# First attention: a third bank for the shifted scores, and a bank shared between scores and transposes

## The chip, the cores and the metric

The kernel runs on one core of one Trainium2 chip. The metric is the device time of one launch in microseconds (us), lower is better. TensorE is called PE here, VectorE DVE, ScalarE ACT, GpSimd POOL and SyncE SP.

## The reference

Two layers on 8 batches of 512 tokens of width 128. Each layer normalises its input and adds an attention and a mixture of experts to it. The change touches only the attention of the first layer, which has 16 heads of width 8:

```python
qkv = (x @ w_qkv).reshape(b, s, 3, N_HEADS, HEAD_DIM)
q, k, v = jnp.moveaxis(qkv, 2, 0)
scores = jnp.einsum('bqhd,bkhd->bhqk', q, k) * SCALE
attn = jax.nn.softmax(scores, axis=-1)
out = jnp.einsum('bhqk,bkhd->bqhd', attn, v).reshape(b, s, d)
return out @ w_proj + b_proj
```

## The kernel before, in words

The program has three parts that run one after the other: `prepare_and_mix` (normalisation, projections and the first mixture of experts), `attend` (the first attention), and `second_layer`. Only `attend` is changed.

`attend` works through 8 batches `b`. A batch has two **octets** of 8 heads (`o` = 0, 1), an octet has 8 **steps** (`s`), and a step is a **quad**: four heads against 128 keys and 512 queries each. The softmax needs the maximum of each row of scores before the exponential, so every quad is computed twice:

- `score` (PE): four matmuls of 32 rows, one per head, that use the four row groups of the array, each into a bank of its own. They hold the leading parts of queries and keys in bf16.
- `maxima` (DVE): one reduction of 512 columns per head, out of that bank.
- when the 32 units of an octet are reduced, `split_maxima` (DVE), `transpose_maxima` (PE), `keep_maxima` (ACT) and a DMA (SP) put the negated maxima as two extra rows beside the queries.
- `shifted` (PE): the exact scores minus the maximum, one matmul of 74 rows per head in bf16, each into a bank.
- `exponentiate` (ACT): one exponential per head out of that bank into `probs`, which has room for two quads.
- `values` (PE): four float32 matmuls of the quad's `probs` with the values, side by side in four column groups, added over four steps in one bank, `o_bank`.
- after four steps: `keep_products` (ACT) copies `o_bank` out, `transpose_products` (PE) turns it, `normalize` (DVE) divides by the sum. Once per batch also `transpose_attention` (PE), `keep_attention` (ACT), `project` (PE) and `add_input` (DVE).

The first round of scores runs three quads (`LEAD = 3`) ahead, into the next octet. There are eight PSUM banks: before, two for shifted scores (`E_RING`), four for scores (`S_RING`), `o_bank`, and `misc`, into which all transposes and the projection go.

The order is written out by hand: `octet` of each engine issues its own instructions, each engine runs its list in order, and semaphores join them. `s_full` and `s_free` count scores written and reduced, `e_full` and `exp_done` shifted scores written and exponentiated, `av_done` finished `values`; `ot_full`, `ot_free`, `mt_free`, `at_full`, `at_free`, `pj_full` and `xt_free` guard `misc`. PE's order in a step before is: `score` of a quad three ahead, `shifted` of heads 0 and 1, `values` of the step before, `shifted` of heads 2 and 3, and after that a transpose or the projection if one is due.

The matmuls of `score`, `shifted`, `values` and `project` all carry the line of the helper `mm` (L1050), and are told apart by their operands: `lead` for `score`, `qs,ks` for `shifted`, `probs,vw` for `values`, `wproj,attT` for `project`. L1096 are float32 transposes, L1103 that of the maxima.

## Time and profile before

| what | value |
|---|---|
| median of three runs | 1060.21 us (1059.63 to 1060.72) |
| profiled execution, own time | 1058.19 us |
| its span, first to last instruction | 1056.5 us |
| mean granted PE clock | 0.934 |
| PE busy | 869.3 us, 82% |
| DVE busy | 823.3 us, 78% |
| ACT busy | 680.4 us, 64% |
| POOL busy | 415.1 us, 39% |

The shares are means over three parts with different limits. The first attention lies between 282 and 699 us. The busy time of a pipelined PE says little on how near it is to its limit. The distance between the starts of instructions, which the timeline shows, says more, and a wait is best read from what the waiting instruction was released by.

### The profile page before, as it was taken

Reading aid. Unit: us, or ns where it says so; the run is one execution under the profiler, and the core shown is the slowest. Engines: PE = TensorE matmul, PEld = TensorE weight load, DVE = VectorE, ACT = ScalarE, POOL = GpSimd, SP = SyncE. Lnnn points to the kernel's source line nnn. Section 1 sums busy time; section 2 is a strip of 40 time slices with the busy share of each in tenths; the row PEclk is TensorE's granted clock in tenths of the full one; section 3 lists DMA queues with packets and bytes.
Section 4 is the critical chain, followed back from the end, with each engine's and each line's share of the span. In section 5 each row is a group of like instructions: output and inputs, shape, how many; then the busy total and the mean of one; then the engine's idle time right before and its main releaser. Section 6 shows DMA issues by size and latency. Waiting matters only on the chain. (4 is left out here: it accounts for less than half of the span.)

```text
span 1056.5 us, 16753 instructions
## 1 busy us (share of the span) xinstructions
PE 869.3 (82%) x4904; PEld 482.8 (46%) x4904; DVE 823.3 (78%) x1880; ACT 680.4 (64%) x1473; POOL 415.1 (39%) x349
## 2 busy tenths in 40 slices
PE   3899999998599999998999999859897986978502
PEld 1677777775222222222222222126665875866401
DVE  6676666768888888888888888338869979987896
ACT  4788778875167777777777777746353776675220
POOL 4487878777250000000000000000177750778885
PEclk9799999999789999999999999969998998998855
DMA  4554542272263434332332330000012432554223
GB/s 151 116 115 116 116 111 75 59 145 72 91 169 63 83 62 80 65 81 64 72 66 66 67 67 2 1 19 1 6 48 81 113 109 52 114 100 75 33 26 98
DMA packets 98386, 80.57 MB, mean 76 GB/s; under 512 B 9650, under 2 KB 94720, under 8 KB 98048
## 3 DMA queue, kind: packets, MB, share of 16 engines
q1 hardware_dynamic: 87040, 71.17, 28.0%
q0 software_dynamic: 11264, 8.43, 4.6%
q8 instruction: 37, 0.61, 0.2%
q14 instruction: 45, 0.37, 0.1%
HBM read 46.13 MB, written 32.85 MB: 75 GB/s over the span
## 5 line engine op out<-in xcount | busy, mean ns | idle before, releaser
L1009 ACT ACTIVATE probs<-banks 128x512 f32<-128x512 f32 x512 | 278.3, 598 | 111.8 <-PE banks L1050 111.7
L931 DVE TENSOR_REDUCE mx<-banks 128x1 f32<-128x512 f32 x480 | 298.1, 682 | 58.1 <-PE banks L1050 57.3
L1050 PE MATMUL banks<-qs,ks 74*128 74x512 bf16 x512 | 166.8, 389 | 14.4 <-ACT probs L1009 4.8
L1433 POOL DMA_INDIRECT x_all<-ys,index x64 | 119.7, 1870 | 63.9 <-DMA ys<-yg 39.0
L566 ACT ACTIVATE w<-banks,C 128x128 f32<-128x128 f32 x384 | 109.6, 374 | 50.5 <-PE banks L646 46.3
L1050 PE MATMUL banks<-probs,vw 128*32 128x512 f32 x1024 | 137.1, 608 | 4.6 <-ACT oT L1015 2.2
L1050 PEld LDWEIGHTS banks<-qs,ks 74*128 74x128 bf16 x512 | 37.1, 96 | 177.7 <-ACT probs L1009 165.6
L900 POOL COPY vw<-v_all 128x512 f32<-128x512 f32 (+1 forms) x8 | 4.9, 611 | 283.5 <-PE banks L1050 280.4
L1418 POOL DMA_INDIRECT xs<-rows,index x64 | 74.6, 1166 | 82.4 <-DVE gate_hi L1547 63.6
L334 POOL TENSOR_TENSOR w<-w 128x512 f32<-128x512 f32 x64 | 81.9, 1280 | 53.8 <-ACT w L566 44.9
L1948 PE MATMUL banks<-w,hid 128*128 (+1 forms) x616 | 80.7, 287 | 21.8 <-ACT hid L1821 21.7
L1948 PEld LDWEIGHTS banks<-w,hid 128*128 128x128 f32 x616 | 75.9, 201 | 31.1 <-issue 30.1
L1050 PE MATMUL banks<-lead 32*128 32x512 bf16 x480 | 66.3, 394 | 22.4 <-DVE mx L931 19.9
L424 DVE TENSOR_TENSOR w<-banks,C 128x512 f32<-128x512 f32 x64 | 43.9, 686 | 19.1 <-PE banks L646 18.9
L437 DVE SCALAR_TENSOR_TENSOR x_all<-banks,C,x_all 128x128 f32<-128x128 f32 x128 | 44.8, 350 | 15.5 <-PE banks L646 12.1
L646 PE MATMUL banks<-W_high,hT_high 128*128 128x512 f32 x96 | 44.9, 468 | 7.2 <-DVE hT_low L454 5.4
L1050 PEld LDWEIGHTS banks<-lead 32*128 32x128 bf16 x480 | 16.7, 91 | 73.9 <-DVE mx L931 60.9
L315 POOL TENSOR_TENSOR w<-w 128x256 f32<-128x256 f32 x64 | 46.9, 733 | 5.0
L1948 PE MATMUL banks<-w,xgT 128*128 x180 | 45.6, 397 | 3.3 <-ACT xgT L1804 2.1
L1798 ACT ACTIVATE hid<-banks 128x1024 f32<-128x1024 f32 x16 | 16.3, 1024 | 48.3 <-PE banks L1948 48.3
L646 PE MATMUL banks<-W_high,x_high 128*128 128x512 f32 x96 | 45.7, 476 | 0.0
L339 POOL TENSOR_TENSOR w<-w 128x512 f32<-128x512 f32 x32 | 40.9, 1279 | 6.5 <-DVE w L424 2.2
(240 smaller groups left out, 1656.0 us busy)
## 6 DMA issues: line engine op xcount, KB each, us to landing
ks<-qk_parts SPq DMA_DIRECT2D x48, 192.0 KB
qs<-qk_parts SPq DMA_DIRECT2D x144, 64.0 KB
leading<-lead SPq DMA_DIRECT2D x64, 128.0 KB, 2.4
lead<-leading SPq DMA_DIRECT2D x32, 256.0 KB, 3.0
qk_parts<-lead SPq DMA_DIRECT2D x48, 128.0 KB, 2.4
xs<-zrow SPq DMA_DIRECT2D x10, 580.5 KB, 7.6
xg<-xs SPq DMA_DIRECT2D x22, 258.0 KB, 3.5
ys<-yg SPq DMA_DIRECT2D x22, 256.0 KB, 2.3
```

The costliest lines, as they stand in the source:

```text
L315: pool.tensor_tensor(to[i % 2], a[:, 0:2 * P], a[:, 2 * P:4 * P], ALU.add).then_inc(done, 1)
L334: pool.tensor_tensor(a[0], a[0], a[1], ALU.add).then_inc(summed, 1)
L424: v.tensor_tensor(part[g % JOBS_HELD][:, k * GW:(k + 1) * GW].rearrange("p (e d) -> p e d", d=P), e_bank[n % RING].rearrange("p (e d) -> p ...
L437: ins = v.scalar_tensor_tensor(x, e_bank[n % RING][:, e * P:(e + 1) * P], c[:, e:e + 1], x, ALU.mult, ALU.add)
L566: last = act.activation(part[g % JOBS_HELD][:, k * GW + e * P:k * GW + (e + 1) * P], e_bank[n % RING][:, e * P:(e + 1) * P], ACT.Copy, sca ...
L646: return nc.tensor.matmul(out, lhsT, rhs, start=start, stop=stop)
L931: v.tensor_reduce(mx[:, o, at:at + 1], s_bank[slot(S_RING, par, o, u)], AX.X, ALU.max).then_inc(s_free, 1)
L1009: act.activation(probs[:, s % 2, j, :], e_bank[slot(E_RING, par, o, s * QUAD + j)], ACT.Exp, scale=SCALE).then_inc(exp_done, 1)
L1050: return nc.tensor.matmul(out, lhsT, rhs, start=start, stop=stop)
L1418: pool.indirect_dma_start(xs[h][:, :], bass.IndirectOffsetOnAxis(index[:, h, c, k:k + 1], 0), rows[:, h * HTILE + k, :], None).then_inc(sc ...
L1433: pool.indirect_dma_start(x_all[:, i * P:(i + 1) * P], None, ys[h][:, :], bass.IndirectOffsetOnAxis(index[:, h, c, k:k + 1], 0), compute_o ...
L1948: return nc.tensor.matmul(o, lhsT, rhs, start=start, stop=stop)
```

## The change

It does five things in `attend`.

1. `E_RING` goes from 2 to 3. The eighth bank for it is found by giving up `misc` as a bank of its own: `misc` is now `s_bank[0]`, the bank in which head 0 of every score quad lands. As 128 units are no multiple of 3, `readers` gets a rule for the place where the ring starts anew every four octets.
2. PE's order in a step becomes: `shifted` 0 and 1, `score`, `shifted` 2 and 3, the transpose or projection if one is due, `values` of the step before.
3. The shared bank is guarded on both sides. Before a transpose or projection PE waits until DVE has reduced head 0 of the quad just scored (`taken`, on `s_free`). Before the next `score` it waits for whoever reads the bank: `ot_free` (steps 2 and 7), `at_free` (step 3), `xt_free` (step 4), `mt_free` (step 6).
4. DVE's `normalize` and `add_input` go one step earlier and stand between head 2 and head 3 of a quad (before: after head 1). ACT's two copies of `misc` stand after a whole quad of exponentials, one step earlier. `shifted` 0 and 1 wait for `exp_done` once in place of twice.
5. At the start two quads are scored ahead instead of three, and the second step of the first octet catches up with two. The clearing of `mhl` goes from DVE to POOL, the bf16 identity from DVE to ACT.

```diff
-    E_RING, S_RING = 2, 4
+    E_RING, S_RING = 3, 4
     e_bank = [banks[:, i, :] for i in range(E_RING)]
     s_bank = [banks[:, E_RING + i, :] for i in range(S_RING)]
-    o_bank, misc = banks[:, 6, :], banks[:, 7, :]
+    o_bank, misc = banks[:, E_RING + S_RING, :], s_bank[0]
 
...
+        at = (2 * par + o) * UNITS + u
+        back = ring if at >= ring else at + 4 * UNITS - max(i for i in range(4 * UNITS) if i % ring == at % ring)
+        return (2 * b + o) * UNITS + (u - back + 1)
+
+    def ahead(s, begin):
+
+        if begin and s < STEPS - LEAD:
+            return [(1, q) for q in ((2,), (3, 4), (5,), (6,), (7,))[s]]
+        return [(1, s + LEAD) if s < STEPS - LEAD else (2, s + LEAD - STEPS)]
 
...
         def _(v):
-            v.memset(mhl[:, :, 2:4, :], 0.0)
-            v.tensor_copy(identb[:, :], ident[:, :]).then_inc(filled, 1)
...
-                        elif more2:
-                            maxima(b + 1, 1 - pb, o, s + LEAD - STEPS, js)
-                        if js[0] == 0:
-                            if s == 2 and not begin:
-                                normalize(b - 1 + o, 3 if o == 0 else 1)
-                            if o == 0 and not begin and s == 4:
-                                add_input(b - 1)
-                            if s == 7:
-                                normalize(b, 2 * o)
+                    quads = ahead(s, begin)
+                    for c, (k, q) in enumerate(quads):
+                        for js in ((0, 1, 2), (3,)):
+                            if k == 1 and more1:
+                                maxima(b + o, (pb + o) % 2, 1 - o, q, js)
+                            if k == 2 and more2:
+                                maxima(b + 1, 1 - pb, o, q, js)
+                            if c == len(quads) - 1 and js[0] == 0:
+                                if s == 1 and not begin:
+                                    normalize(b - 1 + o, 3 if o == 0 else 1)
+                                if o == 0 and not begin and s == 3:
+                                    add_input(b - 1)
+                                if s == 6:
+                                    normalize(b, 2 * o)
...
             def octet(b, pb, o, more1, more2):
                 begin = isinstance(b, int) and b == 0 and o == 0
                 for s in range(STEPS):
-                    exponentiate(b, pb, o, s, (0, 1))
-                    if s == 3 and o == 0 and not begin:
+                    exponentiate(b, pb, o, s, range(QUAD))
+                    if s == 2 and o == 0 and not begin:
                         keep_attention(b - 1)
-                    if s == 6 and more1:
+                    if s == 5 and more1:
                         keep_maxima(b + o, 1 - o)
-                    exponentiate(b, pb, o, s, (2, 3))
                     if s == 0 and not begin:
                         keep_products(b - 1 + o, 3 if o == 0 else 1)
                     if s == 4:
...
                 t = s % NT
+                if js[0] == 0:
+                    ge(pe, exp_done, readers(E_RING, par, o, b, s * QUAD + 1))
                 for j in js:
                     h = o * OCT + s // NT * QUAD + j
-                    ge(pe, exp_done, readers(E_RING, b, o, s * QUAD + j))
+                    if j > 1:
+                        ge(pe, exp_done, readers(E_RING, par, o, b, s * QUAD + j))
                     mm(e_bank[slot(E_RING, par, o, s * QUAD + j)], ks[0:ROWS + 2, par, h, t * P:(t + 1) * P], qs[0:ROWS + 2, par, h, :]).then_inc(e_full, 1)
...
-            pe.wait_ge(filled, 1)
+            pe.wait_ge(filled, 2)
 
             def first():
                 transpose_maxima(0, 0, mt_free, 0)
-                for s in range(LEAD):
+                pe.wait_ge(mt_free, 1)
+                for s in range(LEAD - 1):
                     score(0, 0, 1, s)
 
             def octet(b, pb, o, more1, more2):
                 begin = isinstance(b, int) and b == 0 and o == 0
...
-                    if s < STEPS - LEAD:
-                        if more1:
-                            score(b + o, (pb + o) % 2, 1 - o, s + LEAD)
-                    elif more2:
-                        score(b + 1, 1 - pb, o, s + LEAD - STEPS)
-                    for js in ((0, 1), (2, 3)):
-                        shifted(b, pb, o, s, js)
-
-                        if js[0] == 0:
-                            if s > 0:
-                                values(b, pb, o, s - 1)
-                            elif not begin:
-                                values(b - 1 + o, (pb + 1 + o) % 2, 1 - o, STEPS - 1)
+                    shifted(b, pb, o, s, (0, 1))
+                    if s == 2 and not begin:
+                        ge(pe, ot_free, 2 * n)
+                    if s == 3 and o == 0 and not begin:
+                        ge(pe, at_free, b)
+                    if s == 4 and o == 0 and not begin:
+                        ge(pe, xt_free, b)
+                    if s == 6 and more1:
+                        ge(pe, mt_free, n + 2)
+                    if s == 7:
+                        ge(pe, ot_free, 2 * n + 1)
+                    taken = None
+                    for k, q in ahead(s, begin):
+                        if k == 1 and more1:
+                            taken = score(b + o, (pb + o) % 2, 1 - o, q)
+                        if k == 2 and more2:
+                            taken = score(b + 1, 1 - pb, o, q)
+                    shifted(b, pb, o, s, (2, 3))
+                    if taken is not None and (s in (5, 6) or not begin and s in ((1, 2, 3) if o == 0 else (1,))):
+                        ge(pe, s_free, taken)
 
                     if s == 1 and not begin:
                         transpose_products(b - 1 + o, 3 if o == 0 else 1, ot_free, 2 * n - 1)
@@ -1163,6 +1183,11 @@
                             transpose_products(b, 2 * o, mt_free, n + 2)
                         else:
                             transpose_products(b, 2 * o, ot_free, 2 * n)
+
+                    if s > 0:
+                        values(b, pb, o, s - 1)
+                    elif not begin:
+                        values(b - 1 + o, (pb + 1 + o) % 2, 1 - o, STEPS - 1)
 
```

PE, second octet of the first batch, step 1 before. `lead` rows are `score`, `qs,ks` rows `shifted`, `probs,vw` rows `values`, `ident,oT` the transposes of the products:

```order
L1050 MATMUL banks<-lead 128x512 [waits s_free]
L1050 MATMUL banks<-lead 128x512 x2
L1050 MATMUL banks<-lead 128x512 [waits s_free]
L1050 MATMUL banks<-qs,ks 128x512 [waits exp_done] x2
L1050 MATMUL banks<-probs,vw 32x512 [waits exp_done,o_kept]
L1050 MATMUL banks<-probs,vw 32x512 x3
L1050 MATMUL banks<-qs,ks 128x512 [waits exp_done] x2
L1096 MATMUL banks<-ident,oT 128x128 [waits o_kept,ot_free]
L1096 MATMUL banks<-ident,oT 128x128 x3
```

The same step in the changed program:

```order
L1058 MATMUL banks<-qs,ks 128x512 [waits exp_done]
L1058 MATMUL banks<-qs,ks 128x512
L1058 MATMUL banks<-lead 128x512 [waits s_free]
L1058 MATMUL banks<-lead 128x512 x2
L1058 MATMUL banks<-lead 128x512 [waits s_free]
L1058 MATMUL banks<-qs,ks 128x512 [waits exp_done] x2
L1108 MATMUL banks<-ident,oT 128x128 [waits o_kept,ot_free,s_free]
L1108 MATMUL banks<-ident,oT 128x128 x3
L1058 MATMUL banks<-probs,vw 32x512 [waits exp_done,o_kept]
L1058 MATMUL banks<-probs,vw 32x512 x3
```

The transposes stood after `values` and the second pair of `shifted`; now they stand ahead of `values`, with `s_free` among their waits, and the `score` behind them waits for `ot_free` as well.

DVE, the same octet, from its first maximum on: L931 is a maximum, L948 and L952 are `normalize`, before:

```order
L931 TENSOR_REDUCE mx<-banks 128x1 [waits m_split,s_full]
L931 TENSOR_REDUCE mx<-banks 128x1 [waits s_full] x9
L948 RECIPROCAL rden<-banks 128x16 [waits ot_full]
L952 TENSOR_TENSOR att<-banks,rden 128x4x32 [waits rden_ready]
L931 TENSOR_REDUCE mx<-banks 128x1 [waits s_full] x12
```

And now (L938 a maximum, L955 and L959 `normalize`):

```order
L938 TENSOR_REDUCE mx<-banks 128x1 [waits m_split,s_full]
L938 TENSOR_REDUCE mx<-banks 128x1 [waits s_full] x6
L955 RECIPROCAL rden<-banks 128x16 [waits ot_full]
L959 TENSOR_TENSOR att<-banks,rden 128x4x32 [waits rden_ready]
L938 TENSOR_REDUCE mx<-banks 128x1 [waits s_full] x12
```

`normalize` has 7 maxima of its octet's list ahead of it where it had 10: it stands one step earlier, before the last head of a quad.

## Rows read from the trace of the kernel before

**Rows 1.** Page, busy time and share of the span.
```profile
PE 869.3 (82%) x4904; PEld 482.8 (46%) x4904; DVE 823.3 (78%) x1880; ACT 680.4 (64%) x1473; POOL 415.1 (39%) x349
```

**Rows 2.** Windows, a stretch inside the attention; PEclk is the granted clock.
```profile
482.00:533.00 51.00, 46.08 (x287) 13.01 (x286) 42.34 (x77) 36.96 (x72) 0.61 (x1) 1.00 0.31 69
```

**Rows 3.** Waits, 300 to 700 us: us in total, times, longest.
```profile
PEld banks L1050 <- ACT probs L1009: 161.8, 286, 1.6
ACT probs L1009 <- PE banks L1050: 101.7, 193, 2.0
```

**Rows 4.** Page, costliest groups: busy, mean ns, idle before and releaser.
```profile
L1009 ACT ACTIVATE probs<-banks 128x512 f32<-128x512 f32 x512 | 278.3, 598 | 111.8 <-PE banks L1050 111.7
```

**Rows 5.** Timeline, last octet (no scores): start, us, engine, what.
```profile
675.95 2.17 ACT L1009 ACTIVATE probs<-banks 128x512 f32<-128x512 f32 x4 [0.72 <-PE banks L1050]
677.08 0.10 PEld L1050 LDWEIGHTS banks<-qs,ks 74*128 74x128 bf16 x1 [0.39 <-ACT probs L1009]
677.40 1.07 PE L1050 MATMUL banks<-probs,vw 128*32 128x512 f32 x8
678.40 0.60 PE L1050 MATMUL banks<-qs,ks 74*128 74x512 bf16 x2
678.83 1.68 ACT L1009 ACTIVATE probs<-banks 128x512 f32<-128x512 f32 x3 [0.72 <-PE banks L1050]
```

**Rows 6.** Timeline of PE, first octet of batch 1.
```profile
345.42 0.61 PE L1050 MATMUL banks<-qs,ks 74*128 74x512 bf16 x2
345.86 0.60 PE L1096 MATMUL banks<-ident,oT 128*128 128x128 f32 x4
346.40 0.39 PE L1050 MATMUL banks<-lead 32*128 32x512 bf16 x4
...
349.85 0.39 PE L1050 MATMUL banks<-lead 32*128 32x512 bf16 x1 [0.17 <-DVE mx L931]
350.17 0.61 PE L1050 MATMUL banks<-qs,ks 74*128 74x512 bf16 x2
350.70 1.06 PE L1050 MATMUL banks<-probs,vw 128*32 128x512 f32 x8
...
352.31 1.13 PE L1050 MATMUL banks<-wproj,attT 128*128 128x128 f32 x8
353.37 0.40 PE L1050 MATMUL banks<-lead 32*128 32x512 bf16 x4
```

**Rows 7.** Timeline of DVE, the same octet.
```profile
348.02 0.25 DVE L948 RECIPROCAL rden<-banks 128x16 f32<-128x16 f32 x1
...
348.51 3.67 DVE L931 TENSOR_REDUCE mx<-banks 128x1 f32<-128x512 f32 x6
353.80 1.29 DVE L931 TENSOR_REDUCE mx<-banks 128x1 f32<-128x512 f32 x2 [1.61 <-PE banks L1050]
355.00 0.68 DVE L958 TENSOR_TENSOR x_all<-banks,x_all 128x512 f32<-128x512 f32 x1
355.60 1.28 DVE L931 TENSOR_REDUCE mx<-banks 128x1 f32<-128x512 f32 x2
...
357.24 5.05 DVE L931 TENSOR_REDUCE mx<-banks 128x1 f32<-128x512 f32 x8
```

**Rows 8.** Timeline of PE, the maxima's transposes: first octet of batches 0 and 7.
```profile
309.16 0.22 PE L1103 MATMUL banks<-identb,mhl 128*128 128x128 bf16 x1
...
661.37 0.22 PE L1103 MATMUL banks<-identb,mhl 128*128 128x128 bf16 x1
```

**Rows 9.** Timeline, beginning of the attention.
```profile
283.16 10.23 DVE L931 TENSOR_REDUCE mx<-banks 128x1 f32<-128x512 f32 x16 [0.98 <-PE banks L1050]
...
295.24 1.84 PE L1050 MATMUL banks<-probs,vw 128*32 128x512 f32 x8
```

**Rows 10.** Timeline of PE, `values` in the last steps of the attention.
```profile
662.81 1.06 PE L1050 MATMUL banks<-probs,vw 128*32 128x512 f32 x8
...
691.67 1.07 PE L1050 MATMUL banks<-probs,vw 128*32 128x512 f32 x8 [0.96 <-ACT probs L1009]
```

More of the change, by code:

```diff
@@ L848, in slot, with readers @@
         return ((2 * par + o) * UNITS + u) % ring
-    def readers(ring, b, o, u):
-        return (2 * b + o) * UNITS + u - ring + 1
+    def readers(ring, par, o, b, u):
+        at = (2 * par + o) * UNITS + u
[5 more added lines that the diff above has]
+        return [(1, s + LEAD) if s < STEPS - LEAD else (2, s + LEAD - STEPS)]
     def rounds(eng, first, octet, last):
@@ L908, in first @@
             def first():
+                pool.memset(mhl[:, :, 2:4, :], 0.0).then_inc(filled, 1)
                 spread(0, 0)
@@ L978, in octet @@
                 for s in range(STEPS):
-                    for js in ((0, 1), (2, 3)):
-                        if s < STEPS - LEAD:
-                            if more1:
-                                maxima(b + o, (pb + o) % 2, 1 - o, s + LEAD, js)
-                        elif more2:
-                            maxima(b + 1, 1 - pb, o, s + LEAD - STEPS, js)
-                        if js[0] == 0:
-                            if s == 2 and not begin:
-                                normalize(b - 1 + o, 3 if o == 0 else 1)
-                            if o == 0 and not begin and s == 4:
-                                add_input(b - 1)
-                            if s == 7:
-                                normalize(b, 2 * o)
+                    quads = ahead(s, begin)
[12 more added lines that the diff above has]
+                                    normalize(b, 2 * o)
                     if s == STEPS - LEAD - 1 and more1:
@@ L1043, in last @@
                 keep_attention(NB - 1)
+            act.activation(identb[:, :], ident[:, :], ACT.Copy).then_inc(filled, 1)
             rounds(act, lambda: keep_maxima(0, 0), octet, last)
@@ L1064, in score @@
                     if j in (0, QUAD - 1):
-                        ge(pe, s_free, readers(S_RING, b, o, max(u, s * QUAD + QUAD - 2)))
+                        ge(pe, s_free, readers(S_RING, par, o, b, max(u, s * QUAD + QUAD - 2)))
                     mm(s_bank[slot(S_RING, par, o, u)], ql[g, par, quad, t * P:(t + 1) * P], kl[g, par, quad, :]).then_inc(s_full, 1)
+                return (2 * b + o) * UNITS + s * QUAD + 1
             def shifted(b, par, o, s, js):
@@ L1120, in project @@
                 last.then_inc(pj_full, 1)
-            pe.wait_ge(filled, 1)
+            pe.wait_ge(filled, 2)
             def first():
                 transpose_maxima(0, 0, mt_free, 0)
-                for s in range(LEAD):
+                pe.wait_ge(mt_free, 1)
+                for s in range(LEAD - 1):
                     score(0, 0, 1, s)
@@ L1132, in octet @@
                 for s in range(STEPS):
-                    if s < STEPS - LEAD:
-                        if more1:
-                            score(b + o, (pb + o) % 2, 1 - o, s + LEAD)
-                    elif more2:
-                        score(b + 1, 1 - pb, o, s + LEAD - STEPS)
-                    for js in ((0, 1), (2, 3)):
-                        shifted(b, pb, o, s, js)
-                        if js[0] == 0:
-                            if s > 0:
-                                values(b, pb, o, s - 1)
-                            elif not begin:
-                                values(b - 1 + o, (pb + 1 + o) % 2, 1 - o, STEPS - 1)
+                    shifted(b, pb, o, s, (0, 1))
[18 more added lines that the diff above has]
+                        ge(pe, s_free, taken)
                     if s == 1 and not begin:
```

## The prediction

> **What bounds the kernel now.** I read the page first, then the windows and waits of the attention, then its timeline engine by engine. In the page no engine is full: DVE is busy 78% of the span and ACT 64% [rows 1]. In 51 us of the attention DVE works 42.3 and ACT 37.0, at a granted clock of 1.00 [rows 2], so clock and transfers (a share of 0.31) aren't the limit there. The waits are mutual: PE waits for ACT's exponentials, ACT for PE [rows 3, 4]. That is a ring of waits, not a full engine.
>
> The last octet, without scores, shows the ring alone [rows 5]: PE's `values` 677.40, `shifted` 2 at 678.40, ACT starts 0.43 later at 678.83. The period from 675.95 to 678.83 is 2.88 us: two exponentials (half of 2.17 = 1.08), 0.05 to the released `shifted` (675.95 + 1.08 to 677.08), 0.32 to `values` (677.40), 1.00 for `values`, 0.43 to ACT. With two banks `shifted` 3 of a step needs the exponential of head 1 of the same step, and `values` stands between the pairs. ACT idles 0.72 of each 2.88.
>
> Sizes, all at full clock [rows 6]: four concurrent `score` occupy PE for 0.32 (349.85 to 350.17), a `shifted` pair ahead of `values` 0.53, another pair 0.44 (345.42 to 345.86), four transposes 0.54, the projection 1.06. So PE needs 0.32 + 0.53 + 1.00 + 0.44 = 2.3 a plain step. DVE [rows 7]: 3.67 for 6 maxima, that is 0.62 each with overlap, 2.48 a quad; `normalize` 0.49 (348.02 to 348.51); `add_input` 0.60; splitting the maxima 0.36 (355.60 + 1.28 to 357.24). `score` to DVE's start is 0.43 (353.37 to 353.80). ACT: 4 x 0.54 = 2.17.
>
> From the maxima's transposes of batch 0 to those of batch 7 pass 661.37 - 309.16 = 352.2 us, 50.3 a batch [rows 8]. A batch is 16 steps, so 3.15 a step, between the ring's 2.88 and more where transposes or DVE come in.
>
> **The change, loop by loop.** The edit of the ring and of PE's order are one answer. `shifted` 0 and 1 need only head 2 of the step before; `shifted` 2 its head 3; `shifted` 3 head 0 of the same step. The new ring is: exponential 0.54, 0.05, 0.32 to `values`, 1.00, 0.43 = 2.34 in place of 2.88. ACT (2.17) and PE (2.3) are under it, DVE (2.48) is over it. What is late next is DVE, with PE in a second ring: the `score` of head 3 waits for DVE's last maximum of the quad before. End of that maximum, 0.06 to the score (348.51 + two maxima, 1.28, to 349.85), 0.32, 0.53, `values` 1.00, `shifted` pair 0.44, `score` to DVE 0.43, the quad 2.48: 5.26 for two steps, 2.63 each. This ring is in the old order as well, hidden under 2.88.
>
> **The shared bank.** A use of it waits until DVE has reduced head 0 (0.62 + 0.06 after the quad's start), and the next `score` for its reader. I walk an octet with these sizes. Times are from `score` of step 0, which finds DVE ending its quad at 0.24.
> Step 0: `score` 3 at 0.30, second pair 0.62, `values` 1.15, first pair 2.15.
> Step 1: `score` 2.59, DVE starts 3.01, transposes 3.72, `values` 4.26, first pair 5.26; DVE divides at 4.87, and bank and divided products are free at 5.44.
> Step 2: `score` 5.70. The guard is passed with 0.26 to spare.
> With attention transposes and projection (first octet of a batch) the next scores are at 8.78, 12.38, 14.76, 17.98, 21.06, and the next octet at 23.72. In it ACT's copy ends near 8.4 and `add_input` near 11.8, both ahead of PE. Without them (second octet): 8.33, 10.95, 13.58, 16.55, 19.63, and 22.29. What sets the longer steps is PE's own transposes and projection, and DVE's head 0 in steps 3, 5 and 6; the reader guards bind nowhere. A batch takes 23.7 + 22.3 = 46.0 in place of 50.3.
>
> Seven batches' distance [rows 8]: 7 x 4.3 = 30.2 us. This is nearly the whole answer.
>
> **Beginning.** DVE reduces 16 units in 10.23, 0.64 each, before steady steps, and PE is at half rate (`values` 1.84) [rows 9]. Two quads are now ahead and the first exponentials start some 5 us earlier, but the same 8 quads have to pass DVE from 283.2 on, and they end no sooner than 8 x 2.48 later, near 303. With DVE idle 0.9 before the fourth quad, 1.4 before the sixth and some tenths elsewhere (PE is busy with half-rate `values`) I get the maxima's transposes at 307.2 in place of 309.16: 2 us. Between 0 and 5. The moved clearing and identity are run while PE would wait for DVE anyway, and at most 0.5 us.
>
> **End.** Before, last maxima's transposes to last `values`: 691.67 - 661.37 = 30.3 [rows 8, 10]. Now ten steps without scores: five at 2.34; three with transposes (0.54 more, 0.1 of it hidden) at 2.8; two in which ACT's copy of the products makes ACT the longest, about 2.66. That is 25.4, plus 1.2 around them: 26.6. I leave 0.5 for DVE's statistics that stand ahead of `normalize` there. Gain 3.2. The tail after it is the same.
>
> SP's transfer of the maxima has its copy at step 5 as before and its user at the next octet, over 5 us later by the walk; POOL's spreading of the values waits for `values` of two octets before. Both hidden.
>
> **Sum.** 2.0 + 30.2 + 3.2 = 35.4. The profiled execution took 1058.2, so 1022.8; it lies 2.0 below the median of the runs, so the median comes to 1024.8. I forecast **1025**.
>
> Bounds. What the trace of before doesn't show is how exactly engines meet when nothing but DVE has slack: hand-overs, and waits on several semaphores in front of one matmul. No gain in hand-overs would be less than zero, and in the best case DVE never idles: per batch 64 x 0.62 + 4 x 0.49 + 2 x 0.36 + 0.6 = 43.0, 7.3 less than before. On the other side each 0.1 us more in a step's ring costs 11 us over 112 steps. I take the walk as it is, since its delays reproduce the old ring's 2.88.
>
> The Trainium skill, Trace Analysis (Optimizing Tensor Performance, Matmuls), speaks against the shared bank: independent groups should rotate through different PSUM banks, so that reading one out overlaps with the next group. By that rule each of the seven uses per batch would stand in line; the rival on the shared bank below is that case. The trace shows no shared bank, so no row bears it out.
>
> **Rivals.**
> - *Smaller gain.* The ring with DVE closes later than walked, by 0.15 us a step: in rows 6 and 7 PE's start and DVE's idle 1.61 show that they rarely meet well. 112 x 0.15 = 17: about **1042**. For it: no slack is left in the second ring. Against it: its delays are measured ones. 19%.
> - *DVE full.* If PE arrives in time everywhere, 51 us for seven batches, and 1004 with both ends; half-way to it is **1014**. Against it: 2.63 > 2.48 with the order given. 9%.
> - *Slower, by the shared bank.* PE stands at the next `score` until DVE has divided, the second `shifted` pair stands behind it, ACT starves and `values` comes late, so DVE's next quad as well. It decides from 4.3 / 7 = 0.62 us per use on; at 1.0 us per use a batch loses 7.0 and gains 4.3: +2.7 x 7 = 19, less 5 for both ends: **1074**. Against it: the guards have 0.2 to 0.5 us in hand, and `normalize` stands as late as it can without holding PE. 5%.
> - *Clock.* If PE fell to half rate in part of the attention (`values` 1.84 for 1.06), steps would be 4 us. At a seventh of the steps that eats 20 us: 1045. The granted clock is 1.00 now, with more idle PE than after [rows 2]. 3%. The Trainium skill, TensorE: Matmul & The Clock Gate (A second HAM failure mode), tells of oscillation where PE idles shortly at each cycling of banks; here the trace speaks against it.
> - *Nothing changes*: a limit outside, such as loads, fixes the steps. No row shows a transfer waited for there. 2%.
>
> **Numbers.** Forecast within 1015 to 1036: 62%. Range for 8 in 10: 1010 to 1045. What can be told from no change is about 0.2%, 2 us. Faster 0.93, same 0.02, slower 0.05.
>
> **What would show it.** ACT's idle before exponentials falls from 0.72 of a plain step without scores, and the last octet's period to 2.34. The maxima's transposes lie 46.0 us a batch apart (rival: 48.5; full DVE: 43). DVE's idle before maxima drops to some 2 us an octet. PE waits on DVE's maxima rather than on exponentials. Waits for `normalize`, `add_input` and ACT's copies in front of `score` stay under 0.1 us; if they are 0.5 and more, the shared bank's rival is right. The prediction is wrong if the distance of batches is over 48, or if PE's granted clock drops.

## The result, and the profile after

The changed kernel takes 1045.01 us in the median (four runs, 1044.37 to 1053.5), the kernel before in the same comparison 1060.47. The ratio is 0.9857, with a 95% interval of 0.982 to 0.9894: 1.1 to 1.8% faster. The forecast was 1025 with a range up to 1045. The sign is right, the gain is 15 us and not 35, and the time lies at the outer edge of the range, just outside. The prediction was wrong.

The profiled execution took 1044.94 us, its span 1043.2. Page of the changed kernel, busy time and the groups that answer to [rows 1, 4]:

```profile
PE 872.7 (84%) x4904; PEld 482.6 (46%) x4904; DVE 825.7 (79%) x1878; ACT 675.0 (65%) x1474; POOL 414.6 (40%) x350
...
L938 DVE TENSOR_REDUCE mx<-banks 128x1 f32<-128x512 f32 x480 | 300.4, 683 | 45.2 <-PE banks L1058 44.0
L1017 ACT ACTIVATE probs<-banks 128x512 f32<-128x512 f32 x512 | 268.6, 601 | 99.2 <-PE banks L1058 98.1
```

The shares hardly moved, and ACT's idle time before exponentials went only from 111.8 to 99.2 us. These totals alone would say that little happened. The timeline says more. From the maxima's transposes of batch 0 to those of batch 7 (the changed kernel's PE, as [rows 8]), and those of batch 1 and of the octets around the middle between them:

```profile
310.03 0.23 PE L1115 MATMUL banks<-identb,mhl 128*128 128x128 bf16 x1
...
333.01 0.23 PE L1115 MATMUL banks<-identb,mhl 128*128 128x128 bf16 x1
...
357.74 0.23 PE L1115 MATMUL banks<-identb,mhl 128*128 128x128 bf16 x1
...
650.75 0.22 PE L1115 MATMUL banks<-identb,mhl 128*128 128x128 bf16 x1
```

340.7 us where the kernel before took 352.2. The first octet pair outside the loop is 22.98 + 24.73 = 47.7 us; the walk had said 46.0. The mean over seven is 48.7, so the pairs inside the loop are longer still.

PE's first pairs of `shifted` in three successive steps without a transpose, and what stands between them (timeline of PE):

```profile
337.46 0.61 PE L1058 MATMUL banks<-qs,ks 74*128 74x512 bf16 x2
338.00 0.54 PE L1058 MATMUL banks<-lead 32*128 32x512 bf16 x4
338.48 0.61 PE L1058 MATMUL banks<-qs,ks 74*128 74x512 bf16 x2
339.01 1.06 PE L1058 MATMUL banks<-probs,vw 128*32 128x512 f32 x8
340.01 0.61 PE L1058 MATMUL banks<-qs,ks 74*128 74x512 bf16 x2
...
342.82 0.61 PE L1058 MATMUL banks<-qs,ks 74*128 74x512 bf16 x2
```

337.46 to 342.82 is 5.36 us for two steps, 2.68 each: the ring with DVE, one short step and one long. And 337.46 to 338.00 is 0.54: a `shifted` pair in front of `score` takes 0.54, where the forecast had put 0.44. The 0.44 of [rows 6] was a pair in front of float32 transposes. The kernel before has the 0.54 as well, in a step whose `score` waits for nobody (timeline of PE):

```profile
342.32 0.60 PE L1050 MATMUL banks<-qs,ks 74*128 74x512 bf16 x2
342.86 0.40 PE L1050 MATMUL banks<-lead 32*128 32x512 bf16 x4
```

A step in which the shared bank is used, here by transposes (timeline of PE, second octet of the first batch, step 1):

```profile
320.37 0.54 PE L1058 MATMUL banks<-lead 32*128 32x512 bf16 x4
...
321.53 0.66 PE L1108 MATMUL banks<-ident,oT 128*128 128x128 f32 x4
322.12 1.06 PE L1058 MATMUL banks<-probs,vw 128*32 128x512 f32 x8
323.12 0.61 PE L1058 MATMUL banks<-qs,ks 74*128 74x512 bf16 x2
323.66 0.55 PE L1058 MATMUL banks<-lead 32*128 32x512 bf16 x4
```

It takes 3.29 us (1.16, 0.59, 1.00, 0.54), where the walk's step 1 took 3.11 (1.13, 0.54, 1.00, 0.44).

Windows (stretch, length, busy time with counts of PE, PEld, DVE, ACT, POOL, granted clock, DMA share, GB/s) show a second thing that wasn't forecast:

```profile
296.00:301.00 5.00, 5.00 (x21) 0.78 (x24) 2.56 (x5) 2.82 (x6) 3.28 (x4) 0.50 0.90 157
...
311.00:358.00 47.00, 45.85 (x286) 12.93 (x286) 42.09 (x77) 35.95 (x72) 2.32 (x4) 1.00 0.33 75
454.00:503.00 49.00, 45.75 (x270) 12.34 (x269) 39.76 (x71) 33.23 (x65) 0.61 (x1) 0.93 0.34 72
```

The clock is at its upper level (2.4 GHz, shown as 1.00) in between, but at the lower one (0.50) at the start for longer than before (until 303.8 us, before until 296.8), and it falls once in the middle: the mean of 454 to 503 us is 0.93. That is where the loop over batches turns. Both signs that the prediction named for being wrong are there: batches lie over 48 us apart, and the granted clock drops.

### The profile page after: what moved, and what is told of

Its sections match the earlier page's. It is cut to its first block and busy times, and to the rows that moved or that the text cites. A ratio compares the mean times of both kernels' runs of the same rounds, so it can differ in the third digit from the quotient of the medians.

```text
span 1043.2 us, 16740 instructions
## 1 busy us (share of the span) xinstructions
PE 872.7 (84%) x4904; PEld 482.6 (46%) x4904; DVE 825.7 (79%) x1878; ACT 675.0 (65%) x1474; POOL 414.6 (40%) x350
## 5 line engine op out<-in xcount | busy, mean ns | idle before, releaser
L938 DVE TENSOR_REDUCE mx<-banks 128x1 f32<-128x512 f32 x480 | 300.4, 683 | 45.2 <-PE banks L1058 44.0
L1017 ACT ACTIVATE probs<-banks 128x512 f32<-128x512 f32 x512 | 268.6, 601 | 99.2 <-PE banks L1058 98.1
L1058 PE MATMUL banks<-qs,ks 74*128 74x512 bf16 x512 | 160.2, 393 | 4.8 <-ACT probs L1017 4.6
L1058 PE MATMUL banks<-probs,vw 128*32 128x512 f32 x1024 | 139.6, 618 | 0.1
L1058 PE MATMUL banks<-lead 32*128 32x512 bf16 x480 | 69.6, 399 | 8.0 <-DVE mx L938 6.2
L1058 PEld LDWEIGHTS banks<-lead 32*128 32x128 bf16 x480 | 19.5, 91 | 74.2 <-DVE mx L938 48.3
```

The source lines that it names most:

```text
L938: v.tensor_reduce(mx[:, o, at:at + 1], s_bank[slot(S_RING, par, o, u)], AX.X, ALU.max).then_inc(s_free, 1)
L1017: act.activation(probs[:, s % 2, j, :], e_bank[slot(E_RING, par, o, s * QUAD + j)], ACT.Exp, scale=SCALE).then_inc(exp_done, 1)
L1058: return nc.tensor.matmul(out, lhsT, rhs, start=start, stop=stop)
```

## Experiments

Each kernel ran beside the kernel before on the same chip; the medians of the kernel before were 1060.5 to 1063.1 there. "Written out" means the loop over batches 2 to 5 replaced by straight code.

| kernel | median us | lowest to highest | ratio to before, 95% interval |
|---|---|---|---|
| changed | 1045.0 | 1044.4 to 1053.5 | 0.9857 [0.982, 0.9894] |
| changed, old beginning | 1045.2 | 1040.7 to 1047.8 | 0.9832 [0.9789, 0.9876] |
| changed, written out | 1039.4 | 1038.3 to 1044.5 | 0.9802 [0.9756, 0.9849] |
| written out, further matmuls at the start | 1040.3 | 1039.0 to 1044.4 | 0.9818 [0.9788, 0.9849] |
| written out, old beginning | 1039.0 | 1036.9 to 1043.6 | 0.9768 [0.9744, 0.9792] |
| before, written out | 1058.0 | 1055.6 to 1061.1 | 0.9961 [0.9937, 0.9985] |
| old order of PE | 1109.6 | 1106.1 to 1122.5 | 1.0494 [1.042, 1.0568] |
| two banks, private bank | 1065.7 | 1061.5 to 1070.4 | 1.0036 [1.0014, 1.0058] |
| two banks, shared bank | 1067.2 | 1064.2 to 1075.0 | 1.0063 [1.0006, 1.012] |
| written out, half maxima | 1005.6 | 1003.9 to 1007.9 | 0.9489 [0.9467, 0.9512] |
| before, written out, half maxima | 1039.0 | 1036.6 to 1043.5 | 0.9786 [0.9752, 0.9821] |

**What holds a plain step now: DVE's maxima over half the columns**

```diff
-v.tensor_reduce(mx[:, o, at:at + 1], s_bank[slot(S_RING, par, o, u)], AX.X, ALU.max)
+v.tensor_reduce(mx[:, o, at:at + 1], s_bank[slot(S_RING, par, o, u)][:, 0:NTOK // 2], AX.X, ALU.max)
```

> The changed kernel with the loop written out and DVE's maxima taken over the first half of each row only, 256 of 512 columns, so that this part of the work is left out. It shows what holds a plain step once DVE is quick. Theory (the ring with DVE, 5.36 for two steps, is what holds plain steps at 2.68; under it lies PE's own work, a shifted pair ahead of score taking 0.54 and not the 0.44 that was forecast, so 0.32 + 0.53 + 1.00 + 0.54 = 2.39): plain steps 2.4, a batch 43, 33 us less than the written-out one, 1006. Rival (PE's work is 2.3 as forecast): plain steps 2.3 to 2.34, 1000. Rival (PE, not DVE, holds the steps already): no change, 1039.

1005.6 us, 34 less than the written-out one. An octet takes 20.70 and 22.45 to 22.68 in place of 22.99 and 24.72, a batch 43.3. Timeline of PE in two plain steps:

```profile
390.98 0.40 PE L1058 MATMUL banks<-lead 32*128 32x512 bf16 x4
391.31 0.61 PE L1058 MATMUL banks<-qs,ks 74*128 74x512 bf16 x2
391.85 1.06 PE L1058 MATMUL banks<-probs,vw 128*32 128x512 f32 x8
392.85 0.61 PE L1058 MATMUL banks<-qs,ks 74*128 74x512 bf16 x2
393.38 0.40 PE L1058 MATMUL banks<-lead 32*128 32x512 bf16 x4
```

390.98 to 393.38 is 2.40 us: 0.33, 0.54, 1.00, 0.53. PE is busy without a gap, and its own work is 2.40, not the forecast's 2.3. The ring with DVE was what held the changed kernel's plain steps at 2.68. The same edit to the kernel before:

> The kernel before with its loop written out and DVE's maxima over 256 of 512 columns, so that this part of the work is left out, as in the changed kernel with half maxima, which that made 34 us faster (1005.6 against 1039.4). Theory (before, plain steps are held by the ring of PE and ACT at 2.88 and not by DVE): plain steps stay at 2.88, only the steps with normalize and add_input get shorter, 15 us less than the written-out one before, 1042. Rival (DVE was the limit before as well): 30 us less or more, 1028 or under.

1039.0, 19 us less than its written-out form where 15 were expected and the rival said 30. Plain steps stay at 2.88, as these two starts of `score` show (timeline of PE):

```profile
385.08 0.39 PE L1050 MATMUL banks<-lead 32*128 32x512 bf16 x4
...
387.96 0.40 PE L1050 MATMUL banks<-lead 32*128 32x512 bf16 x4
```

So before, a quicker DVE helped the steps with `normalize` and `add_input` and those next to them (2.99 to 2.88 behind `normalize`), but not the steps of 2.88. After the change the plain steps go from 2.68 to 2.40. That is the mark of a bound that has moved.

**The third bank or the order: two banks**

```diff
-    E_RING, S_RING = 3, 4
+    E_RING, S_RING = 2, 4
...
-    o_bank, misc = banks[:, E_RING + S_RING, :], s_bank[0]
+    o_bank, misc = banks[:, E_RING + S_RING, :], banks[:, 7, :]
...
-                if js[0] == 0:
-                    ge(pe, exp_done, readers(E_RING, par, o, b, s * QUAD + 1))
                 for j in js:
...
-                    if j > 1:
+                    if True:
                         ge(pe, exp_done, readers(E_RING, par, o, b, s * QUAD + j))
```

The private variant is this, without the guards in front of `score` and the waits for `taken`. The shared variant keeps `misc` as `s_bank[0]`, with its guards.

> The changed kernel with two banks for shifted scores and a bank of its own for transposes and projection, so without the guards of sharing; PE's new order, DVE's and ACT's new positions and the new beginning stay. Theory (with two banks any order keeps a ring of 2.88: one exponential 0.54, 0.05, 0.32, values 1.00, 0.43, and the exponential of head 0 0.54): plain steps near 2.9, no gain over the kernel before, 1060 plus or minus 4. Rival (PE's order makes the gain, the third bank adds little): 1045 to 1050.

> As the one with two banks and a private bank, but transposes and projection share a score bank under the changed kernel's guards; its distance to that run is the price of sharing in this order. Theory (the guards are passed with time in hand, only the wait for DVE's head 0 costs, and this ring is longer than PE's work): 0 to 0.3 us at each of seven uses, 0 to 15 us over the private one. Rival (sharing is what ate the changed kernel's missing 20 us, 0.4 us a use): at least 20 us over it.

With two banks the gain is gone: 1065.7 and 1067.2. So the third bank is needed for it; the new places of `normalize`, `add_input` and ACT's copies are in these variants too and gain nothing here, and with three banks they weren't tested alone. Octets outside the loop take 24.4 and 25.74 us, as in the kernel before (24.43 and 25.64). Private variant, timeline of PE, one plain step from `score` to `score`:

```profile
378.41 0.40 PE L1058 MATMUL banks<-lead 32*128 32x512 bf16 x4
378.95 0.88 PE L1058 MATMUL banks<-qs,ks 74*128 74x512 bf16 x2
379.76 1.06 PE L1058 MATMUL banks<-probs,vw 128*32 128x512 f32 x8
380.75 0.60 PE L1058 MATMUL banks<-qs,ks 74*128 74x512 bf16 x2
381.29 0.47 PE L1058 MATMUL banks<-lead 32*128 32x512 bf16 x4
```

378.41 to 381.29 is 2.88 again: with two banks the new order has the same ring as the old one. The private variant is 0.4% over the kernel before and outside the 1060 plus or minus 4 that was expected; a part is a dearer turn of the loop (29.2 us for that octet, 26.2 for its neighbours; before 26.5 and 25.7). The shared one is 1.5 us over the private one, as expected, with a scatter that is larger. Sharing costs nothing in the octets outside the loop (24.4 and 25.8 in both). Inside the loop octets take 24.49 and 26.18 with the private bank and 24.74 and 26.55 with the shared one, 0.6 us more a batch. With two banks sharing itself is free, and its guards cost something only in the loop. With three banks a private bank would be a ninth, so what the wait for head 0 costs there isn't shown.

**The order: three banks with PE's old order**

```diff
-                    shifted(b, pb, o, s, (0, 1))
                     if s == 2 and not begin:
                         ge(pe, ot_free, 2 * n)
...
                             taken = score(b + 1, 1 - pb, o, q)
+                    shifted(b, pb, o, s, (0, 1))
+                    if s > 0:
+                        values(b, pb, o, s - 1)
...
                     shifted(b, pb, o, s, (2, 3))
...
-                    if s > 0:
-                        values(b, pb, o, s - 1)
```

> The changed kernel (three banks, shared bank, guards) with PE's order of before: score, shifted 0 and 1, values, shifted 2 and 3, transpose. Theory (the third bank breaks the old ring in either order, 1.08 + 0.05 + 1.00 + 0.43 = 2.56, so plain steps take the 2.68 of the ring with DVE; but a transpose stands directly ahead of the next score, which waits for normalize, about 0.8 us at each of seven uses a batch): plain steps 2.7, steps with a use over 4, in all 30 us slower than the changed kernel, 1075. Rival (sharing is free in any order, the guards hide): 1045 plus or minus 4.

1109.6, and the direction was right with a price over twice as high as expected. Plain steps do take 2.69 (`shifted` 374.15 to 376.84, the second fence, PE alone), but a step with a transpose takes 4.17 (369.98 to 374.15, the first fence, all engines):

```profile
369.98 0.60 PE L1058 MATMUL banks<-qs,ks 74*128 74x512 bf16 x2
...
370.42 0.60 PE L1108 MATMUL banks<-ident,oT 128*128 128x128 f32 x4
371.06 0.26 DVE L955 RECIPROCAL rden<-banks 128x16 f32<-128x16 f32 x1 [0.63 <-PE banks L1108]
...
371.36 0.29 DVE L959 TENSOR_TENSOR att<-banks,rden 128x128 f32<-128x128 f32 x1
...
371.70 0.39 PE L1058 MATMUL banks<-lead 32*128 32x512 bf16 x3 [0.68 <-DVE att L959]
```

```profile
374.15 0.60 PE L1058 MATMUL banks<-qs,ks 74*128 74x512 bf16 x2
...
376.84 0.39 PE L1058 MATMUL banks<-qs,ks 74*128 74x512 bf16 x1
```

Transposes directly ahead of the next `score` leave PE with nothing to do until DVE has divided; DVE itself waits 0.63 for them first. Here the shared bank is as dear as my rival on it said, and `values` between transposes and `score` is what hides it. Outside the loop octets take 26.06 us and, with attention transposes, projection and their readers, 29.41; inside it 26.3 to 26.4 and 30.0 to 31.3. Away from the turn of the loop the clock falls here three times for some 3 us, which the kernel before doesn't show. Two of the windows:

```profile
578.00:588.00 10.00, 8.35 (x44) 3.11 (x44) 5.38 (x10) 5.27 (x10) 0.00 (x0) 0.83 0.35 71
636.00:646.00 10.00, 8.28 (x44) 3.04 (x44) 5.54 (x11) 5.40 (x10) 0.00 (x0) 0.83 0.36 71
```

**The loop**

```diff
-        with eng.Fori(1, NB // 2 - 1) as i:
-            pair(2 * i, False)
+        for i in range(1, NB // 2 - 1):
+            pair(2 * i, False)
```

> The changed kernel with the loop over batches 2 to 5 written out. Octets in the loop took 23.34 and 25.25 us against 22.98 and 24.73 outside, and the one across the loop's turn 29.02, with PE at half rate for some 7 us. Theory (register arithmetic and the turn of the loop cost this, and the stall at the turn lets the clock fall): all octets at 22.98 and 24.73, no half rate, about 3.5 + 3.8 = 7 us less, 1038. Rival (loop and unrolled octets differ by something else, such as transfers, or code of the longer program comes late): same or slower, 1045 to 1050.

> The kernel before with the same loop written out. There the octets in the loop cost 0.25 and 0.04 us more than outside and the turn 0.8, without a fall of the clock. Theory: 4 x 0.29 + 0.8 = 2 us less, 1058.5. Rival (the loop costs both kernels alike): 7 us less, 1053, and then the change's own gain isn't eaten by the loop.

1039.4 and 1058.0: the changed kernel loses 5.6 us of median by its loop. The kernel before, by the paired ratio of 0.9961 [0.9937, 0.9985], loses 0.4%, or 1.6 to 6.7 us. These times alone don't tell whether the two lose alike. The profiles do: from the maxima's transposes of batch 0 to those of batch 7 the written-out kernels take 333.5 and 350.0 us in place of 340.7 and 352.2, so 7.2 less for the changed kernel and 2.2 for the one before. Written out, every octet of the changed kernel takes 22.99 or 24.72, and the clock stays at 1.00. In the loop they take 23.34 and 25.25, and the one across the turn 29.02. The changed kernel at the turn, timeline of PE and then of ACT:

```profile
484.89 0.61 PE L1058 MATMUL banks<-qs,ks 74*128 74x512 bf16 x2
...
487.52 0.39 PE L1058 MATMUL banks<-qs,ks 74*128 74x512 bf16 x1 [0.97 <-ACT probs L1017]
...
489.47 1.03 PE L1058 MATMUL banks<-qs,ks 74*128 74x512 bf16 x2
...
493.05 1.94 PE L1058 MATMUL banks<-probs,vw 128*32 128x512 f32 x8
```

```profile
486.87 2.06 ACT L1017 ACTIVATE probs<-banks 128x512 f32<-128x512 f32 x4 [2.03 <-PE banks L1058]
```

In a plain step an exponential starts 0.43 after the `shifted` pair that it reads. Here ACT starts 1.98 after the pair at 484.89. PE waits 0.97 for it, and after that its work is slow for a time: the `shifted` pair at 489.47 takes 1.03 instead of 0.61, and `values` 1.94 instead of 1.06. The granted clock from 488 to 494 us is at the lower level, 1.2 GHz:

```profile
488.00:494.00 6.00, 6.00 (x28) 1.29 (x20) 3.03 (x7) 3.59 (x7) 0.61 (x1) 0.51 0.67 120
```

The kernel before has a late start at its turn too, with its pair at 491.83 and ACT 1.68 later:

```profile
493.51 2.16 ACT L1009 ACTIVATE probs<-banks 128x512 f32<-128x512 f32 x4 [2.03 <-PE banks L1050]
```

Its clock doesn't fall, and the octet across its turn is only 0.8 us over the same octet outside the loop (26.47 against 25.64). All four looped profiles with PE's new order (the changed kernel, its old beginning, and two banks in both variants) show the fall after the turn, with granted means over 10 us of 0.83, 0.66 and 0.83 in the last three. The kernel before and the old order don't show it at the turn; the old order falls three times elsewhere, as said above, so a late ACT at a turn isn't the only thing that brings it, and in no profile of a written-out kernel does the clock fall between its first full clock in the attention and the last `values`. Why ACT is late at the turn, no row names, and no run tells why the clock falls after it in some kernels and not in others.

**The beginning**

The old beginning takes back the rule for the first octet and scores one step more ahead of it, in the code of PE and of DVE:

```diff
-        if begin and s < STEPS - LEAD:
-            return [(1, q) for q in ((2,), (3, 4), (5,), (6,), (7,))[s]]
...
-                for s in range(LEAD - 1):
+                for s in range(LEAD):
```

The further matmuls go to `o_bank`, whose first use overwrites them:

```diff
+            def warm(n):
+                for i in range(n):
+                    mm(o_bank, ql[:, 0, 0, 0:P], kl[:, 0, 0, :])
+
+            warm(3)
             pe.wait_ge(filled, 2)
...
+                    if s == 0:
+                        warm(3)
...
+                            if begin and q == 4:
+                                warm(3)
                             taken = score(b + o, (pb + o) % 2, 1 - o, q)
```

> The changed kernel with the beginning of the kernel before: three quads scored ahead, no second step that scores two. In the changed kernel PE ran at half rate until 303 us (values 1.94 at 300.45), in the one before until about 296.5. Theory (the early, sparse matmuls of the new beginning delay the full clock): full rate near 297 again, the first transposes of maxima near 308 in place of 310.0, time 1043, 2 us less. Rival (DVE's eight quads bound the beginning whatever the clock): the first exponentials start 5 us later and nothing comes back, transposes at 312 or later, time 1047.

> The changed kernel with the loop written out and the beginning of before (three quads ahead). In profiles the stretch between the first two transposes of maxima was 26.4 to 30.8 us, with either beginning, by when the full clock came. Theory (the beginning moves the median by less than this scatter): 1038 to 1042, the written-out one being 1039.4. Rival (the new beginning gains 2 us by its earlier first exponentials): 1042 or more, median of its stretch 29 or more.

> The changed kernel with the loop written out and nine further matmuls of 512 columns in the first 15 us of the attention, in gaps where PE waits for DVE; their results go into a bank that nobody has read yet and are overwritten. Without them PE stood at half rate until 303 to 309 us. Theory (a fuller PE brings the full clock earlier): full rate by 297, first transposes of maxima at 309 in place of 314, 5 us less than the written-out one, 1034 to 1036. Rival (the clock comes when it comes, or the further matmuls delay scores): 1039 or more.

1045.2, 1039.0 and 1040.3: neither the beginning nor the further matmuls move the median (the intervals of each pair in the table overlap). The theory of the second run held, those of the first and the third didn't: with the old beginning the full clock came at 306.9 us and not near 297, the first transposes of maxima at 312.2, and with further matmuls the full clock came at 302.5. What varies is when the full clock comes. These are the times between the first two transposes of maxima in the profiles: 27.8 (changed), 30.3 (old beginning), 30.8 and 30.6 (written out, new and old beginning), 26.4 (further matmuls), 26.8 (before). The windows from 301 to 306 us of the changed kernel, of its old beginning and of the one with further matmuls, in this order:

```profile
301.00:306.00 5.00, 5.00 (x29) 0.72 (x21) 3.13 (x6) 2.59 (x6) 5.00 (x7) 0.72 0.61 126
```

```profile
301.00:306.00 5.00, 5.00 (x21) 0.70 (x18) 2.56 (x5) 2.17 (x4) 5.00 (x6) 0.50 0.53 109
```

```profile
301.00:306.00 5.00, 4.83 (x27) 0.93 (x24) 3.03 (x6) 3.22 (x6) 5.00 (x6) 0.85 0.85 112
```

The kernel before was at 1.00 in that window. In the one window that is wholly at the lower level PE is busy 5.00 of 5.00 and DVE only 2.56; that PE holds everything there is my reading. The kernel with further matmuls had the shortest stretch in its profile, but no lower median, so whether they bring the clock sooner isn't settled.

## Why the prediction was wrong, step by step

The walk's sum gave 1022.8 for the profiled execution, which took 1044.9. The 22.1 us between them, from the starts of the transposes of maxima and the last `values`:

| term | forecast | measured | miss |
|---|---|---|---|
| seven batches at the pace outside the loop | 322.1 | 334.0, at 47.7 a batch | 11.9 |
| loop: octets in it, and its turn | 0 | 340.7 - 334.0 | 6.7 |
| first transposes after the start | 307.2 | 310.03 | 2.8 |
| last transposes to last `values` | 27.1 | 677.71 - 650.75 = 27.0 | -0.1 |
| after it | 364.8 | 365.5 | 0.7 |

These add up to 22.0; the last tenth lies outside the span.

- **The ring of PE and ACT**: right. 2.88 is gone with the third bank and stays with two (1065.7). In the last octet a step takes 2.40 (two starts of `values` below); forecast was 2.34. The missing 0.06 is in the release: the waiting matmul follows the end of an exponential of 0.60, and I had taken the spacing of 0.54.

```profile
656.12 1.07 PE L1058 MATMUL banks<-probs,vw 128*32 128x512 f32 x8
...
658.52 1.07 PE L1058 MATMUL banks<-probs,vw 128*32 128x512 f32 x8
```

- **What is late next**: right. The ring with DVE runs over two steps, and half maxima release it. It isn't 5.26 long but 5.36.
- **The size that failed**: "another pair 0.44 (345.42 to 345.86)", used as the time from a `shifted` pair to `score`. It was read in front of transposes, which use the whole array like `shifted`. In front of `score`, which uses four row groups side by side, it is 0.54 in the changed kernel and was 0.54 in the kernel before. The prediction priced 0.1 us in each step at 11 us and called it a bound, but this tenth isn't in every step in full: it stands once in the ring with DVE, which is two steps long (5.36 in place of 5.26), and in full only in steps that PE holds. The walk repeated with 0.54, all else as forecast, gives 47.0 us a batch in place of 46.0, an estimate: some 7 of the 11.9 us. The Trainium skill (TensorEngine Tiling (Array Packing), Key Properties) says that changing the tiling mode drains the engine. By that rule, the trace agrees: the tenth stands where the mode changes from the full array to four row groups, and the 0.53 that the prediction read ahead of `values`, which uses column groups, has it too.
- **Two smaller sizes**: the rest lies in two more sizes of the steps that use the shared bank, as the step at 320.37 shows: `values` follows four transposes by 0.59 and not 0.54 (that was read in front of `score`), and the transposes start 1.16 after `score` and not 1.13, since a maximum lasts 0.68 and I had counted the spacing of 0.62. The eight steps of a batch with such a use are together 1.4 us longer than walked, the other eight 0.3.
- **The loop**: not in the walk at all, since I compared seven batches of before as one number (50.3 each). What the loop costs the kernel before (2.2 us between the two transposes) was in that number, but what it costs the changed one was not in mine, which took the pace outside for all octets. Its octets inside are 0.35 to 0.52 longer, and the one across the turn 3.8 longer than the same octet inside. Shorter steps alone aren't the reason: with two banks a step is as long as before, and a batch in the loop is 0.5 us longer than outside with the private bank and 1.1 with the shared one, against 0.3 in the kernel before and 0.9 in the changed one. A part goes with the guards of the shared bank, and in the changed kernel the time sits there: transposes of products follow their `shifted` pair by 0.68 to 0.76 outside the loop and by 0.85 to 0.94 inside. That the guards' register work in the loop is what takes the time is my reading.
- **The shared bank**: the walk's statement that the readers' guards bind nowhere holds. After the transposes `score` follows the pair by the plain 0.54, as elsewhere. What sharing costs is the wait for DVE's head 0 ahead of a transpose, 0.2 to 0.3 us outside the loop and 0.4 to 0.5 inside (0.68 to 0.94 less the 0.44 of a pair in front of transposes). The walk had the wait outside. It spoke of seven uses a batch, but PE's order has eight, five in the first octet and three in the second. The rival at 1074 fell, but the old order shows that its mechanism is real where nothing stands between transpose and `score`.
- **The end**: 27.0 against 27.1 is right as a sum, but not in its parts. Six plain steps at 2.40, three with transposes at 2.83 to 3.03 and one of 2.59 make 25.7 where 25.4 was forecast, and around them lie 1.3 where 1.7 was left.
- **The beginning**: 2 us of gain were forecast, and in the profile 0.9 were lost. The first exponentials did come forward, to 287.2 us from 292.1 (289.4 in the changed kernel with the old beginning), but full clock came later. The runs don't tell the new beginning from the old one.
- **The clock**: a rival of 3% in which the clock falls in the attention. It fell, at the turn of the loop and not from the cycling of banks, and it is a part of 3.8 us, not 20. [rows 2] takes in the turn of the kernel before (its late exponentials start at 493.51) and is at 1.00 all the same. The prediction carried that over to the changed kernel, whose PE idles less, and there the clock fell.
- **The rival "smaller gain"** at 1042 was nearest in time. It blamed hand-overs between PE and DVE; most of the miss was sizes of PE's own work and the loop, so the nearness is luck for the greater part.

## What to carry to other kernels

A size for PE must be read between the same two kinds of matmul as in the new order: the time from one group to the next depends on both, and one tenth more in each of 112 steps would be 1% of this kernel. Before a ring of waits is shortened, write down every ring that lies under it and its length from rows, and put edges of loops and stretches of low clock in the sum as terms of their own. Where two uses share a bank, put independent work of the length of the reader between the use and the next writer: here `values` of 1.0 us hid the readers, and the order that lacks it was 65 us slower. The wait for the bank's first reader ahead of the use stays.

The quickest version with whole maxima is the written-out one, with either beginning: 1039, 2.0 to 2.3% under the kernel before. Maxima over half of the columns take off 34 us more. A softmax doesn't change when its shift does, so the maximum of a half serves as long as no score of the other half lies so far above it that the exponential overflows; that depends on the inputs, and it was run to find the bound, not as a proposal.

## What the runs showed that I had not expected

- At the turn of the loop ACT starts its exponentials 1.98 us after the `shifted` pair in the changed kernel and 1.68 in the one before, in place of 0.43. In all four looped profiles with PE's new order a stretch of 3 to 7 us at the lower clock follows.
- The first splitting of maxima took 1.38 us in the written-out kernel, while POOL ran its products of weights until 312.8. With the old beginning it took 1.59, with further matmuls 0.56, in the kernel before 0.30, and 0.18 in the octets that follow. In the changed kernel it took 0.19, although POOL was at its products from 297.7 to 312.2 there too. The row of the written-out kernel (timeline of DVE):

```profile
311.99 1.38 DVE L945 TENSOR_SCALAR mhl<-mx 128x32 bf16<-128x32 f32 x1
```

  The Trainium skill (SBUF — State Buffer, Who interferes with whom) says that `tensor_scalar` can enter modes that use the pair of ports shared with GpSimd, and that one of the two then blocks the other. By that rule, a `tensor_scalar` beside POOL's work can be lengthened; the 1.38 and 1.59 agree with it, the 0.19 shows that it needn't be, and no run here separates it from other causes.
- Single runs of the same kernel scatter by 4 to 16 us, the kernel before too (4 to 12). The first two transposes of maxima lie 26.4 to 30.8 us apart in the profiles with whole maxima, mostly by when the full clock came.
